# Graph attention with FFN, three layers: a rebuilt slot with leaky ReLU on ScalarE, the first residual in PSUM and other places for the aggregation

## What was changed

The softmax numerator becomes one exponential of a leaky ReLU: ScalarE runs `Prelu` in place over each score tile between the GELUs of blocks 4 to 7, then one `Exp` per tile with the row sum taken by the activation itself; VectorE's `probs` goes, and its four small operations for the shift become two. The first residual and the centred rows stay in the PSUM bank of the aggregation instead of the SBUF tile y1. The aggregation tiles follow the blocks with k = 2, 3, 4 and 5 instead of 2, 3, 7 and 7, and the transposes that spread s_j follow k = 3 instead of k = 5. GpSimd takes the low halves of k = 2 and 6 instead of 2 and 5, and the second FFN matmul goes through k in order. The `turn_h` transposes move ahead of the third row tile of the second matmul. The first half of the second norm moves from the next slot into the slot of its own unit, each engine's list is reordered accordingly, and the pipeline has two slots fewer (50 instead of 52).

```diff
-POOL_LO = (2, 5)
-AGG_AFTER = (2, 3, 7, 7)
+AGG_AFTER = (2, 3, 4, 5)
+SPREAD_AFTER = 3
+POOL_LO = (2, 6)
...
-            for i in range(-2, L * B + 2):
+            for i in range(-2, L * B + 1):
...
 # ScalarE
-            def exps(u, pair):
-                for t in (2 * pair, 2 * pair + 1):
-                    nc.scalar.activation(prob[:, t, :], score[:, t, :], ACT.Exp, bias=shift_pos[:, t:t + 1])\
...
-                    nc.scalar.activation(score[:, t, :], score[:, t, :], ACT.Exp, bias=shift_neg[:, t:t + 1],
-                                         scale=SLOPE).then_inc(exped, steps(1, 2 * NT))
+            def leaky(u, t):
+                act.wait_ge(scored, u.at + steps(t + 1, NT))
+                nc.scalar.activation(score[:, t, :], score[:, t, :], ACT.Prelu, bias=s_i[:, t:t + 1],
+                                     alpha=SLOPE).then_inc(leaked, steps(1, NT))
+            def load_exp_table(u):
+                act.wait_ge(gelu_ready, u.at)
+                nc.scalar.activation(gelu_probe[:, :], zero_col[:, :], ACT.Exp).then_inc(exp_ready, UNIT)
+            def exps(u):
+                act.wait_ge(shifted, u.at + UNIT)
...
+                    nc.scalar.activation(prob[:, t, :], score[:, t, :], ACT.Exp, bias=shift[:, t:t + 1],
+                                         accum_out=denom[:, t:t + 1]).then_inc(prob_set, steps(1, NT))
...
                     if u:
                         gelu(u, k)
+                        hidden_hi(u, k)
...
-                    if u and k > 0:
-                        hidden_hi(u, k - 1)
-                    if prev and k in (3, 4):
-                        normalize2(prev, k - 3)
+                    if prev and k == 0:
+                        normalize2(prev, 1)
+                    if w and 4 <= k:
+                        leaky(w, k - 4)
+                    if w and k == 6:
+                        split_x(w)
...
                 if w:
-                    split_x(w)
-                    for pair in range(NP):
-                        exps(w, pair)
+                    load_exp_table(w)
+                    exps(w)
...
                 if v:
                     h_hi(v, 0)
                     h_hi(v, 1)
-                    load_gelu_table(v)
+                if u:
+                    normalize2(u, 0)
+                if w:
+                    load_gelu_table(w)
 # TensorE
-                terms = [(g, w, k) for k in VEC_LO + list(POOL_LO)
+                terms = [(g, w, k) for k in range(FT)
...
                     feed(u, 1, v)
-                    feed(u, 2, v)
                 if v:
                     turn_h(v, 0)
                     turn_h(v, 1)
                 if u:
+                    feed(u, 2, v)
                     feed(u, 3, v)
 # VectorE
-                    v_.scalar_tensor_tensor(out=y1[:, t, :], in0=ps_acc[pair][:, half * D:(half + 1) * D],
-                                            scalar=recip[:, t:t + 1], in1=x_res[:, t, :],
+                    v_.scalar_tensor_tensor(out=acc(t), in0=acc(t), scalar=recip[:, t:t + 1], in1=x_res[:, t, :],
...
-                    v_.scalar_tensor_tensor(out=h[:, t, :], in0=y1[:, t, :], scalar=mv1[:, t, 0:1],
+                    v_.scalar_tensor_tensor(out=acc(t), in0=acc(t), scalar=mv1[:, t, 0:1],
...
+                if prev:
+                    residual2(prev, 1)
+                    moments(prev.at, 1, y2_set, y2_row, stats2, mv2, moments2)
...
                     if v and k == 3:
                         reciprocals(v)
                         residual1(v, 0)
...
+                    if w and k == 3:
+                        scores(w, 0)
+                    if v and k == 4:
+                        affine1(v, 0)
+                    if v and k == 5:
+                        residual1(v, 1)
+                        moments(v.at, 1, y1_set, acc, stats1, mv1, moments1)
+                    if w and k == 5:
+                        scores(w, 1)
+                        scores(w, 2)
+                    if v and k == 6:
+                        affine1(v, 1)
                 if w:
+                    scores(w, 3)
                     shifts(w)
-                if w:
-                    for t in range(NT):
-                        probs(w, t)
+                if u:
+                    residual2(u, 0)
+                    moments(u.at, 0, y2_set, y2_row, stats2, mv2, moments2)
 # GpSimd
+                if prev:
+                    scale2(prev, 1)
...
+                if u:
+                    add_b2(u, 0)
+                if prev:
+                    affine2(prev, 1)
+                if u:
+                    hidden_lo(u, POOL_LO[0])
...
                 if v:
                     rstd_of(v.at, 1, moments1, mv1, var1, rstd1, rstd1_set, 4)
+                if u:
+                    hidden_lo(u, POOL_LO[1])
+                if w:
+                    split_x(w)
...
+                if u:
+                    scale2(u, 0)
+                    affine2(u, 0)
```

More of the change, by code:

```diff
@@ L130, in gnn_program @@
         top = sb("top", [P, NT])
-        top_leaky = sb("top_leaky", [P, NT])
-        shift_pos = sb("shift_pos", [P, NT])
-        shift_neg = sb("shift_neg", [P, NT])
+        shift = sb("shift", [P, NT])
         score = sb("score", [P, NT, N])
@@ L220, in gnn_program, with lo_ready @@
         hid_hi_set = sem("hid_hi_set")
-        hid_lo_vec = sem("hid_lo_vec")
-        hid_lo_pool = sem("hid_lo_pool")
+        hid_lo_set = [sem("hid_lo_set_dve"), sem("hid_lo_set_pool")]
+        LO_STEP = (1, UNIT // len(POOL_LO))
+        LO_UNIT = (FT - len(POOL_LO), UNIT)
+        def lo_ready(engine, at, k):
+            on_pool = k in POOL_LO
+            done = sum((j in POOL_LO) == on_pool for j in range(k + 1))
+            engine.wait_ge(hid_lo_set[on_pool], at // UNIT * LO_UNIT[on_pool] + done * LO_STEP[on_pool])
         ff_done = sem("ff_done")
@@ L234, in gnn_program @@
         normed3 = sem("normed3")
-        VEC_LO = [k for k in range(FT) if k not in POOL_LO]
         N_PARAMS = 5
@@ L250, in x_first, with acc, y2_row, x_first_row @@
             return both[:, u.parity]
+        def acc(t):
+            return ps_acc[t // 2][:, t % 2 * D:(t % 2 + 1) * D]
+        def y2_row(t):
+            return y2[:, t, :]
+        def x_first_row(u):
+            return lambda t: x_first(u)[:, t, :]
         def last(u):
@@ L263, in unit @@
                 return Unit(i // B, i % B * UNIT, i % 2, B) if 0 <= i < L * B else None
-            for i in range(-2, L * B + 2):
-                slot(unit(i - 2), unit(i - 1), unit(i), unit(i + 1), unit(i + 2))
+            for i in range(-2, L * B + 1):
+                slot(unit(i - 1), unit(i), unit(i + 1), unit(i + 2))
         block = ctx.enter_context(nc.Block())
@@ L301, in load_prepare, with load_mask @@
                 source, layer_before = source_of_x(u)
-                at = u.at
+                if u.has_before():
+                    sp.wait_ge(dotted, u.at)
+                    sp.wait_ge(x_lo_set, u.at)
+                load_x(x_t, source, layer_before, x_in)
+            def load_mask(u):
                 if u.layer == 0:
-                    adj_source = node_rows(adj_rows, u.graph16 * (N // UNIT))
-                    if u.is_first():
-                        load_x(x_t, source, layer_before, x_in)
                     if u.has_before():
-                        sp.wait_ge(masked, at)
-                    sp.dma_start(adj_t[:, :, :], adj_source).then_inc(adj_in, 16)
+                        sp.wait_ge(masked, u.at)
+                    sp.dma_start(adj_t[:, :, :], node_rows(adj_rows, u.graph16 * (N // UNIT))).then_inc(adj_in, 16)
                 else:
@@ L377, in _ @@
             load_prepare(Unit(0, 0, 0, B))
+            load_mask(Unit(0, 0, 0, B))
             load_weights(0)
@@ L381, in _, with slot @@
                 sp.dma_start(b1_col[:, :, :], b1.rearrange("l (k p) -> p l k", p=P)).then_inc(b1_in, 16)
-            def slot(old, prev, u, v, w):
-                if v and v.first_of_layer() and v.layer > 0:
-                    load_weights(2 * v.layer + 1)
+            def slot(prev, u, v, w):
                 if w and not w.is_first():
@@ L389, in slot @@
                     load_residual(v)
+                if u and last(u):
+                    load_first(u)
+                if w and not w.is_first():
+                    load_mask(w)
+                if v and v.first_of_layer() and v.layer > 0:
+                    load_weights(2 * v.layer + 1)
                 if v and v.is_first():
@@ L395, in slot @@
                         load_params(layer)
+                if prev and not last(prev):
+                    store(prev)
                 if w and w.layer == 0:
@@ L398, in slot @@
                 if prev and last(prev):
[L399 to L402, removed]
                     store(prev)
@@ L454, in scale3, with add_b2 @@
                 offset_of(at_last(u), pair, mv3, rstd3, mr3, nmr3, rstd3_set)
[L456 to L460, removed]
```

(138 more changed lines are left out.)

38 lines of the change are left out of this document (7 added, 31 removed).

## The computation

```
mask = adj + eye > 0
for l in range(3):
    si, sj = x @ attn_w[l, :256], x @ attn_w[l, 256:]
    s = si[:, :, None] + sj[:, None, :] + attn_b[l]
    s = where(s >= 0, s, 0.2 * s); s = where(mask, s, -inf)
    agg = softmax(s) @ x
    h = layernorm(x + agg, g1[l], beta1[l])
    ff = gelu(h @ W1[l] + b1[l]) @ W2[l] + b2[l]
    x = layernorm(h + ff, g2[l], beta2[l])
out = plain_layernorm(x_input + x)
```

## Baseline

| | before |
|---|---|
| median of 3 runs | 1862.8 us |
| the profiled execution's own time | 1853.99 us |
| its span | 1852.2 us |
| mean granted TensorE clock | 0.965 |
| VectorE busy | 1636.9 us (88%) |
| TensorE matmuls busy | 1583.8 us (86%) |
| ScalarE busy | 1198.9 us (65%) |
| GpSimd busy | 1192.4 us (64%) |
| the chain that ended last, by engine | VectorE 34%, issue 25%, TensorE 20%, ScalarE 13%, GpSimd 6% |

### Its profile

How to read it: one execution, slowest core, us unless ns; L and a number is a source line. 1 busy time by engine, 2 the same in 40 slices (tenths; PEclk the granted TensorE clock), 3 DMA queues, 4 the chain that set the end, 5 groups by cost and what they waited for, 6 DMA issues and landing times.

```text
span 1852.2 us, 35149 instructions
## 1 busy us (share of the span) xinstructions
PE 1583.8 (86%) x10560; PEld 1420.9 (77%) x10560; DVE 1636.9 (88%) x4016; ACT 1198.9 (65%) x1908; POOL 1192.4 (64%) x1570
## 2 busy tenths in 40 slices
PE   2799889988998899889888999888988888888894
PEld 2688878887787788777887888777877777777784
DVE  5899998999999899988998899889999989999973
ACT  4567767776766666656665666666676666666653
POOL 3456655665665666645564566566787777878787
PEclk9899999999999999999999999999999999999997
DMA  5422232223222211121112111211112112121211
GB/s 190 141 71 81 69 126 80 70 80 115 80 70 85 76 69 47 62 76 47 47 46 92 46 47 47 98 63 58 69 58 92 58 58 81 58 92 58 71 45 46
DMA packets 72927, 137.16 MB, mean 74 GB/s; under 512 B 7200, under 2 KB 44960, under 8 KB 72736
## 3 DMA queue, kind: packets, MB, share of 16 engines
q1 hardware_dynamic: 72736, 134.90, 21.4%
HBM read 101.33 MB, written 33.55 MB: 73 GB/s over the span
## 4 chain that ended last, share of the span: by engine, by line
DVE 34%; issue 25%; PE 20%; ACT 13%; POOL 6%; DVEq 1%; DMA 0%; ACTq 0%; POOLq 0%; SPq 0%
PE ps_hid L726 9%; PE ps_turn L740 6%; DVE prob L886 6%; DVE score L865 4%; DVE hid_lo L954 4%; DVE dot_junk L853 4%; ACT score L595 3%; ACT prob L590 3%; DVE dot_junk L856 3%; ACT L590 3%; PE ps_acc L791 2%; DVE h L938 2%; POOL h_b L463 2%; ACT hid_hi L639 2%; DVE ht_lo L945 1%
## 5 line engine op out<-in xcount | busy, mean ns | idle before, releaser
L791 PE MATMUL ps_acc<-w_hi,hid_hi 128*128 128x256 f32 x1536 | 440.0, 286 | 18.2 <-DVE hid_lo L954 18.1
L791 PE MATMUL ps_acc<-w_hi,hid_lo 128*128 128x256 f32 x1536 | 432.3, 281 | 0.0
L791 PE MATMUL ps_acc<-w_lo,hid_hi 128*128 128x256 f32 x1536 | 432.3, 281 | 0.0
L632 ACT ACTIVATE hid<-ps_hid,b_col 128x512 f32<-128x512 f32 x384 | 263.5, 686 | 215.4 <-PE ps_hid L726 215.4
L436 POOL TENSOR_TENSOR var<-mv,eps_t 128x2 f32<-128x2 f32 x224 | 69.3, 309 | 439.5 <-DVE mv L922 438.7
L726 PE MATMUL ps_hid<-ht_hi,w_hi 128*128 128x512 f32 x768 | 324.1, 422 | 0.0
L726 PE MATMUL ps_hid<-ht_hi,w_lo 128*128 128x512 f32 x768 | 312.2, 407 | 0.0
L726 PE MATMUL ps_hid<-ht_lo,w_hi 128*128 128x512 f32 x768 | 312.0, 406 | 0.0
L791 PEld LDWEIGHTS ps_acc<-w_hi,hid_hi 128*128 128x128 f32 x1536 | 293.2, 191 | 24.0 <-DVE hid_lo L954 24.0
L954 DVE TENSOR_TENSOR hid_lo<-hid,hid_hi 128x512 fp32r<-128x512 f32 x288 | 227.5, 790 | 75.3 <-ACT hid_hi L639 74.8
L791 PEld LDWEIGHTS ps_acc<-w_lo,hid_hi 128*128 128x128 f32 x1536 | 293.2, 191 | 0.0
(11 more groups left out here) (66 smaller groups left out, 3938.7 us busy)
## 6 DMA issues: line engine op xcount, KB each, us to landing
adj_t<-in_adj SPq DMA_DIRECT2D x16, 1024.0 KB, 7.0
x_mid<-x_new SPq DMA_DIRECT2D x32, 512.0 KB, 3.0
no_edge<-masks SPq DMA_DIRECT2D x32, 512.0 KB, 4.1
x_t<-x_mid SPq DMA_DIRECT2D x32, 512.0 KB, 3.9
x_res<-x_mid SPq DMA_DIRECT2D x32, 512.0 KB, 4.8
x_t<-in_x SPq DMA_DIRECT2D x16, 512.0 KB, 6.2
masks<-no_edge SPq DMA_DIRECT2D x16, 512.0 KB, 3.0
x_res<-in_x SPq DMA_DIRECT2D x16, 512.0 KB, 7.0
```

What stands on the lines that cost most here:

```text
L632: nc.scalar.activation(hid[:, k % G_RING, :], ps_hid[k % F1_BANKS][:, :], ACT.Gelu, bias=b1_col[:, u.layer, k:k + 1]).then_inc(hid_set, st ...
L791: mm = nc.tensor.matmul(ps_acc[pair][:, half * D:(half + 1) * D], g[:, k, cols], w[:, k, :], start=(n == 0), stop=(n == len(terms) - 1))
```

## Forecast, written ahead of the run

The bound was the loop between TensorE and VectorE, 37.37 us per slot. Of 4.8 us, about 2.6 per slot would be gained: 48 x 2.6 = 125 us, plus some 8 us at the ends, giving about 1730 us, range 1670 to 1805.

## Timing with the edit

Change in run time: +14.2%.

The changed kernel takes 2127.3 us (median of 4 runs, 2121.36 to 2129.01) against 1862.29 us before: a ratio of 1.1418, 95% interval 1.1392 to 1.1444. It is 265 us slower, not 133 us faster.

A forecast was written before the change was run, and what follows sets the result against it.

The forecast's parts named there:

- VectorE falls from 33.49 to about 28 us of work in a slot: VectorE per slot: dropping the maximum over both exponentials and two small shift operations cuts 33.49 us to about 28.
- the softmax and the transposes of h leave the path to the next slot: Slot end: probabilities and transposes of h should be ready while TensorE still runs the second matmul's third and fourth row tile.
- TensorE alone needs about 32.6 us for a slot: TensorE per slot: without two waits of 1.52 and 1.86 us and some 1.4 us at lower clock, 37.37 - 4.8 = 32.6 us.
- Prelu might need a table of its own: ScalarE, leaky ReLUs between GELUs: two loads of 1.28 us each, 10 us per slot, near 2050 us; slower overall had 0.14.
- ScalarE's time hardly moves, 23.6 us: ScalarE per slot: it keeps eight activations over the scores, so its 23.6 us hardly move.
- the ends of the pipeline save some 8 us with two slots fewer: Pipeline ends: two slots fewer were to save some 8 us over the whole run.
- TensorE's second matmul will wait there for about 2 us: Before the last hidden block's low half, behind both halves of the first norm and GpSimd round trips: about 2 us lost.
- The place of that wait: TensorE's second matmul, waiting for low halves behind the first norm on VectorE and its second GpSimd round trip: about 2 us.

## Looking back

### Why the prediction was wrong

**Main cause of the outcome.** The change is two things. The new softmax (one Exp of a leaky ReLU on ScalarE, no maximum on VectorE) is a gain: alone in the old order it took 1709.3 us against 1865.7 us. The rebuilt slot loses 418 us against that, because it puts work of other graphs ahead of the low halves of the last FFN blocks on three engines whose lists run in order, and on GpSimd also beside VectorE's low half. (A low half is what the high part of a hidden block leaves over; TensorE's second matmul can't go on without it.) Three moves within the engines' lists, told next, brought back 388 of the 418 us. In the changed kernel TensorE waited 2.08 us for the low half of hidden block k = 6 and 2.57 us for that of k = 7 in a slot of 42.68 us, and ran the next 6 us at the lower clock.

**Three pieces of it were shown one by one.** With the leaky ReLUs moved from among the GELUs to behind them the kernel took 1990.0 us instead of 2127.3. With that, and the transposes that spread s_j one block later, 1983.1 us. With these two, and the last low halves ahead of the first norm's second half on VectorE and GpSimd, 1738.8 us. Instead of this last step, holding GpSimd's split of x and one affine back until VectorE had written the shift of the slot gave 1798.2 us. Either takes a stall of 1.7 us off the low half of k = 7 (2.41 to about 0.69 us), and the wait for k = 6 goes from 2.2 us per slot to nothing with the order and to 1.3 us with the work held back, so the 244 and 185 us overlap; both edits together were not tried. Of what is left, 1738.8 against 1709.3 us, 13 us lie before the first graph's transposes of h and behind the last one's; the rest was not taken apart. The last two edits were not tried on the changed kernel without the first two. The residual in PSUM and the second norm's move into its own slot were not tried alone.

**The prediction, step by step.**

- That VectorE falls from 33.49 to about 28 us of work in a slot: right, 28.57 us.
- That the softmax and the transposes of h leave the path to the next slot: right. TensorE's 94.8 us of waiting before the transposes of h over the whole run have become 4.2 us.
- That TensorE alone needs about 32.6 us for a slot: right as far as the traces go. With the leaky ReLUs and the spread moved and the low halves put first, a slot of the second layer took 33.36 us with TensorE busy for 32.11.
- That Prelu might need a table of its own, as the way to slower, near 2050 us: it does not. There are 96 table loads after and 94 before. The kernel did get slower, by another way. The 2050 us don't follow from the two loads per leaky ReLU: 10 us for each of 48 slots are about 490 us, not the 320 us between 1730 and 2050.
- That ScalarE's time hardly moves, 23.6 us: nearly right as a sum, 24.79 us, and the trap. What counted was the order: ScalarE sat 3.15 us before the second leaky ReLU with GELU 6 next in its list.
- That the ends of the pipeline save some 8 us with two slots fewer: wrong. The loop has one slot fewer, and the time before the first graph's transposes of h and behind the last one's grew from 101 to 113 us; the other 262 us of the loss lie in the slots between.
- **The step that failed** is the term "TensorE's second matmul will wait there for about 2 us" (2.2 us in the sum, 4.8 less 2.6). It measured 2.08 + 2.57 us of waits and 2.6 us at the low clock behind them, 7.3 us together. The wait of 2.61 us before the spread of s_j, which the change had moved two blocks earlier, was not in the sum at all. With 9.9 us lost instead of 2.2 us a slot took 42.7 us and not 34.8, and the sign turned.
- The place of that wait was right, the way to it only in part. The prediction had the low halves stand behind both halves of the first norm on VectorE and GpSimd. In the changed kernel the two engines were idle in front of them, 2.65 and 1.67 us, until ScalarE, held up by the leaky ReLUs, had written the high halves. The norm ahead of the low halves showed once the leaky ReLUs and the spread were moved; putting the low halves ahead of it was then worth 244 us.
- Behind the wrong size are two things that the prediction left out: no engine's list was walked through with its waits for the other engines (a score that VectorE writes late stops ScalarE's GELUs), and VectorE's operations were priced without GpSimd beside them (2.41 instead of 0.69 us for one low half).

A rival that fell: that the early spread alone was to blame. With the spread one block later and nothing else the kernel took 2103.8 us; TensorE's wait for GpSimd's low half grew from 101.7 to 197.6 us over the run instead.

### What to carry to other kernels

When work is moved into another engine's list, ask for each item what it waits for and who stands behind it: on an in-order engine a filler that waits is as long as its wait, not as its 0.7 us of work. Put the item that the busiest engine needs next ahead of everything that can be late. Less work on the busiest engine moves the time only if the order leaves that engine's results on time; try the cheaper arithmetic in the old order first, and the new order in a second step.

### What the runs showed of the hardware

**VectorE behind GpSimd.** A VectorE operation with both inputs in SBUF waited for the end of a GpSimd operation that had begun before it, and was not merely slowed by it. The low half of k = 7 ended 0.54 us after GpSimd's split of x in the changed kernel and 0.54 us after it with the leaky ReLUs and the spread moved (1064.65 against 1064.11 us), though it had begun 1.18 us into the split in the first and 0.49 us into it in the second. It took 0.69 us where VectorE began first; then GpSimd's operation took 2.92 instead of 2.36 us. The Trainium skill, "SBUF — State Buffer", section "SBUF: two separate sides", says that the port pair the two engines share is an exclusive lock, taken by a VectorE operation with two SBUF inputs or by a GpSimd one, whoever starts first. These numbers agree. Operations with an input in PSUM kept their time. With the low halves put first, the first norm's centring, its row in PSUM, began inside the split of x (1061.42 to 1064.34 us) and took what it takes elsewhere:

```profile
1062.01 0.88 DVE L915 SCALAR_TENSOR_TENSOR ps_acc<-ps_acc,mv,g_bc 128x256 f32<-128x256 f32 x2
```

One of these took 486 ns on average with its row in PSUM in the changed kernel and 774 ns with its row in SBUF before.

**Prelu and GELU.** Prelu ran between GELUs with no table load, and the loads stayed at two for each slot, 1283 ns each. The Trainium skill, "ScalarE: Activation LUTs", section "Table sets: the hidden batching unit", says that cheap functions are in every set; its list of them doesn't name Prelu, and this run shows that GELU's set has it.

**TensorE's clock.** The two waits of 2.08 and 2.57 us in front of the second matmul, with three matmuls between them, were followed by about 6 us of matmuls that started every 0.21 us instead of 0.12, at a granted clock of 0.50. So these two waits cost about half as much again behind them. The single wait of 2.61 us in the same slot, before the spread of s_j, was followed by a granted clock of 1.00, and so was the wait of some 1.3 us that is left with the low halves put first (1.00 for a slot of 33.36 us).
